# One exponential over the two key-side score banks

## What was changed

The two key-side banks become one tensor of two banks. ScalarE waits for the second tile of a pair and takes the exponential of both tiles in one instruction. TensorE waits, before it writes the first tile of a pair, until the pair before has been read.

```diff
-        score_k = [ctx.enter_context(nc.psum_tensor(f"score_k{i}", [P, S], F32)) for i in range(SK_BUFS)]
+        score_k = ctx.enter_context(nc.psum_tensor("score_k", [P, 2, S], F32))
...
-                            wait(act, exp_ready, cc * TILES + n + 1)
-                            nc.scalar.activation(probs[:, e % PT_QUADS, i, q0:S], score_k[n % SK_BUFS][:, q0:S],
-                                                 ACT.Exp, scale=SCALE[is_b(cc)]).then_inc(exp_done, 1)
+                            if i % 2:
+                                wait(act, exp_ready, cc * TILES + n + 1)
+                                nc.scalar.activation(probs[:, e % PT_QUADS, i - 1:i + 1, q0:S], score_k[:, :, q0:S],
+                                                     ACT.Exp, scale=SCALE[is_b(cc)]).then_inc(exp_done, 2)
...
-                            wait(pe, exp_done, cc * TILES + bank_read(n, SK_BUFS))
-                            ins = nc.tensor.matmul(score_k[n % SK_BUFS][:, q0:S],
+                            if i % 2 == 0:
+                                wait(pe, exp_done, cc * TILES + n)
+                            ins = nc.tensor.matmul(score_k[:, i % 2, q0:S],
...
-                                ins = nc.tensor.matmul(score_k[n % SK_BUFS][:, q0:q0 + P], ident_bf[:], mask_kq[:],
+                                ins = nc.tensor.matmul(score_k[:, i % 2, q0:q0 + P], ident_bf[:], mask_kq[:],
```

## What the kernel has to compute

```python
def _L0_xattn_ref(values, keys, query, mask, Wv, Wk, Wq, Wo, bo):
    ...
    energy = jnp.einsum('nqhd,nkhd->nhqk', q, k)
    energy = jnp.where(mask == 0, jnp.asarray(-1e+20, energy.dtype), energy)
    attn = jax.nn.softmax(energy / jnp.sqrt(jnp.asarray(E, energy.dtype)), axis=-1)
    out = jnp.einsum('nhql,nlhd->nqhd', attn, v).reshape(N, S, H * D)
    return out @ Wo.T + bo
...
# in _L0_ffn_ref: causal attention with 4 key heads, then the top 2 of 8 experts
scores = jnp.einsum('bqhd,bkhd->bhqk', q, k) * scale
scores = jnp.where(causal[None, None], scores, jnp.finfo(scores.dtype).min)
probs = jax.nn.softmax(scores, axis=-1)
...
for e in range(E):
    ...
    g = jax.nn.silu(h @ w1.T) * (h @ w3.T)
    out = out + jnp.einsum('tf,hf->th', g, w2[e]) * wfull[:, e:e + 1]
```

## The kernel as it stood

| | |
|---|---|
| time, median of 3 runs | 822.81 us (822.8 to 825.79) |
| the profiled execution | 822.97 us, span 821.2 us |
| TensorE matmul busy | 712.1 us, 87% |
| VectorE busy | 506.8 us, 62% |
| ScalarE busy | 418.3 us, 51% |
| mean granted TensorE clock | 0.944 of full |
| TensorE / VectorE / ScalarE busy, 190 to 250 us | 56.56 / 53.01 / 40.29 us |
| TensorE / VectorE / ScalarE busy, 370 to 430 us | 55.91 / 45.97 / 35.19 us |

### One profiled run, no edit

The page is one execution under the profiler, slowest core; times in us unless marked ns, Lnnn a source line. Parts: engine busy times, 40 slices in busy tenths (PEclk is TensorE's granted clock), DMA queues, the critical chain, the costliest instruction groups (busy, mean ns, idle before and its releaser), DMA issues. The chain is left out here.

```text
span 821.2 us, 14035 instructions
## 1 busy us (share of the span) xinstructions
PE 712.1 (87%) x4785; PEld 420.1 (51%) x4786; DVE 506.8 (62%) x956; ACT 418.3 (51%) x836; POOL 270.3 (33%) x361
## 2 busy tenths in 40 slices
PE   0366999789989989999988897999899999999992
PEld 0211222223322333544554553545599999999992
DVE  2356898499899987778767786736533333333330
ACT  1223878367666666656656565550344444444430
POOL 3343354122322411412311111111345555555542
PEclk9755999899999999989989999999999999999997
DMA  8699345611820530542864544241122322333221
GB/s 150 221 287 296 121 149 165 196 53 28 240 87 1 175 97 2 152 119 65 253 186 144 135 130 130 68 165 53 28 40 47 52 45 47 51 52 45 46 39 19
DMA packets 48285, 89.90 MB, mean 109 GB/s; under 512 B 9207, under 2 KB 33787, under 8 KB 47071
## 3 DMA queue, kind: packets, MB, share of 16 engines
q1 hardware_dynamic: 34346, 63.66, 26.7%
q0 software_dynamic: 10944, 22.97, 13.1%
q10 hardware_dynamic: 2948, 2.66, 1.2%
HBM read 54.86 MB, written 34.15 MB: 108 GB/s over the span
## 5 line engine op out<-in xcount | busy, mean ns | idle before, releaser
L781 ACT ACTIVATE probs<-score_k 128x512 f32<-128x512 f32 (+3 forms) x512 | 246.0, 513 | 175.3 <-PE score_k L1261 86.1
L1062 DVE TENSOR_REDUCE neg_max<-score_q 128x2 f32<-128x1024 f32 (+3 forms) x256 | 256.5, 1016 | 83.3 <-PE score_q L1241 46.3
L1257 PE MATMUL score_k<-w 99*128 99x512 bf16 (+3 forms) x384 | 140.2, 365 | 23.4 <-DMA w<-max_rows 19.0
L1238 PE MATMUL score_q<-w 97*128 97x512 bf16 (+3 forms) x384 | 143.2, 380 | 8.2 <-DVE neg_max L1062 7.7
L1489 PE MATMUL up<-h_t,up_weights 128*128 128x128 f32 x1248 | 145.7, 275 | 0.0
L1489 PEld LDWEIGHTS up<-h_t,up_weights 128*128 128x128 f32 x1248 | 142.5, 192 | 0.1
L1238 PEld LDWEIGHTS score_q<-w 97*128 97x128 bf16 x384 | 37.8, 101 | 115.9 <-DVE neg_max L1062 64.4
L1617 DVE TENSOR_TENSOR g_t<-up,silu 128x512 f32<-128x512 f32 x39 | 27.0, 692 | 100.9 <-ACT silu L1526 100.9
L1520 ACT ACTIVATE up_weights<-w 128x2048 f32 x39 | 74.4, 1911 | 17.6 <-issue 10.1
L1429 POOL DMA_INDIRECT out<-y,rows_o x39 | 62.6, 1604 | 51.1 <-DVE y L1623 50.2
L1526 ACT ACTIVATE silu<-up 128x512 f32<-128x512 f32 x39 | 23.3, 597 | 109.7 <-PE up L1489 109.7
(11 more groups left out here) (201 smaller groups left out, 841.7 us busy)
## 6 DMA issues: line engine op xcount, KB each, us to landing
w<-in_w POOLq DMA_DIRECT2D x24, 512.0 KB, 4.4
w<-ka_d SPq DMA_DIRECT2D x3, 1536.0 KB, 11.3
w<-qa_d SPq DMA_DIRECT2D x3, 1536.0 KB, 11.7
x<-in_x SPq DMA_DIRECT2D x8, 512.0 KB, 6.8
ka_d<-w SPq DMA_DIRECT2D x4, 768.0 KB, 3.7
qa_d<-w SPq DMA_DIRECT2D x8, 384.0 KB, 5.5
qb_d<-w SPq DMA_DIRECT2D x8, 384.0 KB, 3.2
w<-qb_d SPq DMA_DIRECT2D x2, 1536.0 KB
```

Of the source, the lines that this page charges most:

```text
L781: nc.scalar.activation(probs[:, e % PT_QUADS, i, q0:S], score_k[n % SK_BUFS][:, q0:S], ACT.Exp, scale=SCALE[is_b(cc)]).then_inc(exp_done, 1)
L1062: nc.vector.tensor_reduce(neg_max[:, h // GH, (h - 1) % GH * NT + t:h % GH * NT + t + 1:NT], score_q[pair % SQ_PAIRS][:, :, 0:width], AX.X ...
L1238: ins = nc.tensor.matmul(bank[:, 0:width], stacks(c)[0][0:ROWS_MAX, h, t * P:(t + 1) * P], stacks(c)[1][0:ROWS_MAX, kv(c, h), 0:width], st ...
L1257: ins = nc.tensor.matmul(score_k[n % SK_BUFS][:, q0:S], stacks(cc)[1][0:ROWS_EXP, kv(cc, h), kt * P:(kt + 1) * P], stacks(cc)[0][0:ROWS_EX ...
```

## Expected

The prediction took TensorE's issue and waits in the attention ring with ScalarE, not ScalarE itself, to set the pace. Adding 13 us in full-width and 7 us in causal units, 20 in all, gave 843 us, range 826 to 868.

## Measured

Change in run time: +6.9%.

The changed kernel takes 879.43 us (877.51 to 881.94, 4 runs) against 822.8 us; the ratio is 1.0687, with a 95% interval of 1.0653 to 1.0721. That is 56.6 us slower, above the range that was given.

What follows compares the result with a forecast made beforehand.

Steps and rivals of the forecast that it cites:

- the ring: Attention, TensorE to ScalarE: key matmuls, exponential and way back, claimed at 2.06 us a pair, 4.1 us a full-width step.
- 13 us for the full-width units: Full-width attention units: bare steps go from about 3.7 to 4.1 us, about half of 64 are bare, 13 us.
- 7 us for the causal units: Causal attention units: narrower tiles and shorter exponentials, but masks in the ring; 7 us taken.
- 0.84 us wait for VectorE's maxima: TensorE in an attention step: waits 0.84 us for maxima; the new stall of about 1.2 us was to replace it.
- save about 0.05 us: ScalarE in attention: one exponential over both banks, against two taking 1.08 us, saves perhaps 0.05 us on a waiting engine.
- about 3.7: Bare full-width attention step before the change, in us; all 128 steps average 3.72, to become 4.1.
- The row that the prediction quoted: TensorE in the attention step shown: read as a 0.84 us wait for VectorE's maxima after 1.06 us of value products.
- the prediction's replacement: TensorE in attention: the stall of about 1.2 us behind the second pair replaces the 0.84 us wait, not adding to it.
- strongest counter-case: Attention: VectorE's maxima already hold TensorE longer than the round trip, ending at 816 us; faster by over 0.5%: chance 0.08.

Runs made afterwards that it cites:

- one part alone: Either the changed kernel with the merge undone, both tiles still drained before refill (839.36 us), or the kernel before with the first exponential awaiting the second tile (844.79 us).

## Review

### Why the prediction was right about the ring and wrong about its price

The prediction was 843 us (826 to 868); the kernel took 879.43 us, 822.8 before the change. Two terms of its sum were too small: 13 us for the full-width units, where 24.0 were lost, and 7 us for the causal units, where 34.0 were lost. The step that failed first is its claim that the new round trip takes the place of a 0.84 us wait for VectorE's maxima. That wait did not exist.

In what follows, the key side is the scores that ScalarE's exponentials read, the query side the scores that VectorE's maxima read, and a bare step one in which TensorE has no matmuls besides scores and value products. A half step runs from the first key-side matmul of a pair of tiles to that of the next pair.

**The main cause.** The change made the exchange between TensorE and ScalarE a single-buffered one. The merged exponential starts only when both key tiles are written, and the next tile is written only when both have been read; so each pair costs a full round trip (the ring), 2.00 us in the full-width units, and the next pair's key matmuls cannot overlap any of it. TensorE stands still at the end of each step that has no other work in it: its key-side matmuls waited 4.1 us for exponentials before and 65.8 us after. Given a second pair of banks, with the merged exponential kept, the kernel took 837.62 us in place of 879.43, and that wait was 0.2 us: 41.8 of the 56.6 us lost come from the missing buffer. Undoing the merge, so that each exponential starts on its own tile while TensorE still waits for the whole pair, gave 839.36 us. Each half of the arrangement alone cost 17 to 22 us, both together 57.

**The direction and the ring: right.** The prediction put the ring at 2.06 us a pair and the bare full-width step at 4.1 us. The trace has 2.00 and 4.00. It took the merged exponential to save about 0.05 us on an engine that waits anyway: one of 1.02 us replaces two that take 1.08 back to back, and with both waits kept and two exponentials the kernel took 879.98 us, the same. The Trainium skill's "ScalarE: Activation LUTs", section "What ACT_TABLE_LOAD costs", states 0.833 ns an element for such an instruction; the trace agrees, with 1.022 us for 1024 elements and 0.596 for 512, or 0.832 ns for each further element. Only the fixed part can be saved by merging, and back to back part of that is hidden already: twice 0.596 would be 1.19 us, and the two take 1.08.

**The bare step before, and the wait that was not there: the term that failed first.** The prediction set the bare full-width step to "about 3.7" us, the mean of all 128 steps and also the sum of its 2.8 us of work and 0.84 us of waiting, and so took the rise for 0.4 us. But the mean contains steps that carry projections and transposes; a step with value projections in it, from 201.43 to 206.01 us, took 4.6 us, and the two bare steps behind it 3.04 and 3.10. The 0.84 us were read from a row of the weight loads. A load of a bare step, the value products ahead of it and the matmul that it serves, before the change:

```profile
206.75 1.06 PE L1277 MATMUL pv<-probs,w 128*32 128x512 f32 x8
...
207.75 0.10 PEld L1238 LDWEIGHTS score_q<-w 97*128 97x128 bf16 x1 [0.84 <-issue]
207.75 0.39 PE L1238 MATMUL score_q<-w 97*128 97x512 bf16 x1
```

For these 0.84 us the loads had nothing to do, while TensorE's matmuls worked through the eight value products; the query-side matmul behind them starts without idle time. The row that the prediction quoted is the same 0.84 us behind the same 1.06 us of value products. So there was next to nothing to replace: the stall came on top, a bare step of 3.10 us became one of 4.00, with 0.96 us of it idle, and the full-width units lost 24.0 us where 13 had been put down. That about half of these steps are bare was right: 33 of 64.

**"It replaces the 0.84 us wait rather than adding to it": the same over the whole kernel.** TensorE's matmuls, before and then after:

```profile
PE score_q L1238 <- DVE neg_max L1062: 10.1, 22, 0.9
PE score_k L1257 <- ACT probs L781: 4.1, 11, 0.8
```

```profile
PE score_q L1239 <- DVE neg_max L1063: 4.7, 7, 2.7
PE score_k L1259 <- ACT probs L782: 65.8, 87, 1.2
```

The wait for maxima gave up 5.4 us, and the wait for exponentials grew by 61.7. TensorE works in program order: while it stands at a key tile, the query tile behind it is not computed, and VectorE, which could have worked ahead, idles (132.9 us ahead of its maxima, 83.3 before). The Trainium skill's "PSUM — Partial Sum Buffer", section "Engine vs sequencer instructions", says that matmuls start and complete in program order; the traces here agree: no query-side matmul passes the 0.96 us stall of a bare step. Where TensorE already waited for something else, part of the round trip was absorbed, and this is one reason why the parts do not add: a half step that waited 0.68 us for rows of maxima brought by a DMA took 1.72 us before, 1.72 and 1.77 with one part of the arrangement alone, 2.09 with both. How much of the 57 us that makes over the whole kernel is not shown.

**The causal units: the largest miss.** The prediction took 7 us there for narrower tiles; they lost 34.0. It gave no working for the 7 us. Here too the loss sits in the half steps without value products: in the 40 bare causal steps the second halves took 50.4 us before and 72.4 after, the first halves 67.5 and 67.8. A further 11.6 us lie in the 24 steps with other work, which took 102.2 us before, 113.8 after, and 101.1 and 102.9 with one part alone. The same bare causal step, at a granted clock of 1.00 in both kernels; before:

```profile
485.08 0.38 PE L1257 MATMUL score_k<-w 99*128 99x512 bf16 x1
...
485.84 0.43 PE L1277 MATMUL pv<-probs,vb 128*32 128x128 f32 x8
486.72 0.39 PE L1238 MATMUL score_q<-kb_stack,qb_stack 97*128 97x512 bf16 x1 [0.45 <-DVE neg_max L1062]
...
487.00 0.38 PE L1257 MATMUL score_k<-w 99*128 99x512 bf16 x1
...
488.13 0.34 PE L1257 MATMUL score_k<-w 99*128 99x384 bf16 x1
```

and after:

```profile
532.17 0.38 PE L1259 MATMUL score_k<-w 99*128 99x512 bf16 x1 [0.51 <-ACT probs L782]
...
532.93 0.42 PE L1279 MATMUL pv<-probs,vb 128*32 128x128 f32 x8
...
534.20 0.39 PE L1259 MATMUL score_k<-w 99*128 99x512 bf16 x1 [0.45 <-ACT probs L782]
...
536.37 0.34 PE L1259 MATMUL score_k<-w 99*128 99x384 bf16 x1 [1.01 <-ACT probs L782]
```

3.05 us became 4.20. The value products of the step before, 128 columns wide, take only 0.42 us here, so the first half stalls too (0.45 us); but before the change TensorE stood 0.45 us for maxima in that half, so it grew only from 1.92 to 2.03 us. In this half the prediction's replacement did take place. The second half grew from 1.13 to 2.17 us.

**The clock: not the cause in the full-width units.** There the granted clock rose, from 0.96 to 0.98, and they still lost 24.0 us. In the causal units it fell from 0.95 to 0.93, and TensorE was busy 9.0 us longer, which bounds what the clock can have cost directly; the remaining 25 of the 34.0 us are idle time. Two executions of the changed kernel with mean granted clocks of 0.942 and 0.975 took 880.19 and 878.68 us. No run isolates the clock's share.

**The other side.** The prediction's strongest counter-case, VectorE holding TensorE longer than the round trip, was wrong in the bare full-width steps: a step of 3.10 us grew to 4.00, so they had 0.90 us less slack than the two round trips of a step need.

### What to carry to other kernels

Merging two instructions of a consumer over two buffers halves the number of buffers that the producer sees; the price here was a round trip for each merged pair, and it was paid wherever the producer had no other work or wait between. Before a wait is counted as slack, look at the row of the matmuls: here a weight load's idle 0.84 us hid eight matmuls at work. Before such a merge, write down the ring (produce both, start, consume both, return) and compare it with each half of the step at its barest, not with the mean step, and in units with narrow tiles ask what hides the ring there. If the buffer cannot be had, put all of the producer's other work outside the ring: in this kernel, moving the query-side tiles ahead of the pair gave back 22 of the 57 us.

### What the runs showed that was not expected

Two waits that cost 17 and 22 us alone cost 57 together (839.36, 844.79, 879.43 us against 822). In some steps a wait for something else took in the half microsecond of one part, and not that of both: one such half step took 1.72 us before, 1.72 and 1.77 with one part, 2.09 with both.

VectorE's maximum over one bank read twice costs what two banks cost, 1214 ns against 1215 for the 128x1024 read: with the query side cut to one bank a pair the kernel took 821.57 us, ratio 0.9997 (0.9968 to 1.0026). A row maximum need not be the head's own for a softmax that divides by its sum, as long as the exponentials stay in range, and so two banks can be had for other uses.
